# x by one transfer of whole rows, and the order of the weight loads around it, in an eight-core Mamba-2 and FFN layer

**Profiler page.** One profiled execution on the slowest core, in us unless ns is written; L12 is line 12 of the kernel. 1 busy time (PEld: TensorE's weight loads), 2 busy tenths in 40 slices (PEclk: granted clock), 3 DMA queues, 4 the chain that ended last, 5 costly groups with the idle time before them and its releaser, 6 DMA issues.

```text
span 512.3 us, 6908 instructions; the slowest of 8 cores (505.8 to 512.3 us)
## 1 busy us (share of the span) xinstructions
PE 477.9 (93%) x2433; PEld 371.8 (73%) x2433; DVE 355.1 (69%) x534; ACT 319.2 (62%) x549; POOL 309.7 (60%) x178
## 2 busy tenths in 40 slices
PE   1889789999999999999999999999999999886995
PEld 1778678878878888887888887788888778733542
DVE  2688478796766588767857696676688656974841
ACT  3766586868797687669677965796696653310110
POOL 1574577588949777875969595949768652200000
PEclk9999798999999999999999999999999999988999
DMA  7626485438846963776498669965864424457000
GB/s 190 182 83 185 157 277 178 134 115 255 292 145 201 314 228 137 253 267 207 159 318 288 221 189 305 316 217 211 289 225 173 166 79 162 146 166 264 2 0 20
DMA packets 35890, 98.87 MB, mean 193 GB/s; under 512 B 3728, under 2 KB 10256, under 8 KB 34832
## 3 DMA queue, kind: packets, MB, share of 16 engines
q1 hardware_dynamic: 35856, 98.43, 58.9%
HBM read 98.08 MB, written 0.33 MB: 192 GB/s over the span
## 4 chain that ended last, share of the span: by engine, by line
PE 74%; issue 11%; DVE 9%; ACT 3%; DMA 2%; POOL 1%; SPq 0%; POOLq 0%; DVEq 0%; ACTq 0%
PE bank L60 15%; PE bank L61 15%; PE bank L62 14%; PE bank L917 10%; PE bank L891 8%; PE bank L863 5%; PE bank L895 5%; DVE conv L494 3%; DMA attn<-in_xT 2%; PE bank L906 1%; DVE cT L494 1%; DVE attn L596 1%; DVE attn L519 1%; ACT conv L348 1%; PE bank L849 1%
## 5 line engine op out<-in xcount | busy, mean ns | idle before, releaser
L731 POOL TENSOR_TENSOR w_lo<-w_raw,w_hi 128x1024 fp32r<-128x1024 f32 x72 | 184.1, 2558 | 88.2 <-ACT w_hi L343 88.2
L60 PE MATMUL bank<-x_hi,w_hi 128*128 128x512 f32 (+1 forms) x324 | 133.9, 413 | 19.6 <-DVE x_lo L588 10.4
L494 DVE SCALAR_TENSOR_TENSOR conv<-bank,par,conv 128x511 f32<-128x511 f32 (+2 forms) x192 | 143.2, 746 | 10.7 <-ACT conv L348 6.1
L61 PE MATMUL bank<-x_lo,w_hi 128*128 128x512 f32 (+1 forms) x324 | 126.4, 390 | 0.0
L62 PE MATMUL bank<-x_hi,w_lo 128*128 128x512 f32 (+1 forms) x324 | 125.8, 388 | 0.0
L348 ACT ACTIVATE conv<-bank,par 128x512 f32<-128x512 f32 x64 | 49.4, 773 | 59.8 <-PE bank L62 59.8
L60 PEld LDWEIGHTS bank<-x_hi,w_hi 128*128 128x128 f32 x324 | 62.8, 194 | 32.5 <-issue 10.6
L736 POOL TENSOR_TENSOR f_raw<-f_raw 128x448 f32<-128x448 f32 x48 | 73.6, 1534 | 11.6 <-DMA f_raw<-in_w_ffn 11.5
L343 ACT ACTIVATE w_hi<-w_raw 128x1024 fp32r<-128x1024 f32 x72 | 75.5, 1049 | 3.9 <-DMA w_raw<-in_w_tiles 3.9
L534 DVE TENSOR_TENSOR x_tok<-bank,w_tab 128x512 f32<-128x512 f32 x64 | 43.9, 686 | 48.1 <-PE bank L863 48.0
L891 PEld LDWEIGHTS bank<-x_tok,attn 128*128 128x128 f32 x384 | 52.6, 191 | 29.0 <-issue 26.9
(11 more groups left out here) (125 smaller groups left out, 620.7 us busy)
## 6 DMA issues: line engine op xcount, KB each, us to landing
w_raw<-in_w_tiles SPq DMA_DIRECT2D x72, 512.0 KB, 5.0
f_raw<-in_w_ffn SPq DMA_DIRECT2D x48, 448.0 KB, 5.0
wo_raw<-in_w_out SPq DMA_DIRECT2D x58, 256.0 KB, 5.3
attn<-cum_rows SPq DMA_DIRECT2D x8, 1024.0 KB, 7.3
w_early<-in_w_ffn SPq DMA_DIRECT2D x4, 896.0 KB, 8.2
attn<-in_w_ffn SPq DMA_DIRECT2D x4, 896.0 KB, 13.8
w_middle<-in_w_ffn SPq DMA_DIRECT2D x2, 896.0 KB, 6.5
x_tok<-in_w_ffn SPq DMA_DIRECT2D x2, 896.0 KB, 8.1
```

The costliest lines, as they stand in the source:

```text
L60: nc.tensor.matmul(dst, st_hi, mv_hi, start=first, stop=False)
L61: nc.tensor.matmul(dst, st_hi, mv_lo, start=False, stop=False)
L494: return nc.vector.scalar_tensor_tensor(out=acc, in0=src[:, lo - d:lo - d + n], scalar=scale, in1=acc, op0=ALU.mult, op1=ALU.add)
L731: nc.gpsimd.tensor_tensor(w_lo[m % SPLIT][:, :], w_raw[m % RAW], w_hi[m % SPLIT][:, :].bitcast(F32), ALU.subtract).then_inc(w_lo_done, 1)
```

**Old kernel.**

- time, median of 3 runs: 516.66 us (514.37 to 517.43)
- profiled execution: 514.07 us, span of its slowest core 512.3 us
- spans of the 8 cores: 505.8 to 512.3 us
- TensorE busy: 477.9 us (93%)
- VectorE, ScalarE, GpSimd busy: 355.1, 319.2, 309.7 us
- weight tiles: 72 loads of 512.0 KB, median 5.0 us from issue to landing
- cumulative rows: 8 loads of 1024.0 KB, median 7.3 us
- x: 4 loads of 256.0 KB, median 9.0 us

**Reference program.**

```python
proj = jnp.einsum('bsd,ed->bse', x, in_proj_w)
gate, hBC, dt = proj[..., :INTER], proj[..., INTER:INTER + CONV_DIM], proj[..., INTER + CONV_DIM:]
hBC = silu(causal_conv4(hBC, conv_w) + conv_b)      # hs, B and C
dt = jnp.clip(jax.nn.softplus(dt + dt_bias), DT_MIN, DT_MAX)
A_cum = jnp.cumsum(dt * -jnp.exp(A_log), axis=-1)   # within a chunk of 128 tokens
...
Y = Y_diag + Y_off + hs * D
out = rmsnorm_by_group(Y * silu(gate)) * norm_w @ out_proj_w.T
x = layernorm(x + out)
x = layernorm(x + ffn(x))
```

**Modification.** x is loaded by one transfer instead of four quarters, with one semaphore. The load of tile 1 is issued right behind tile 0, and ScalarE splits tile 1 right behind tile 0. The load of tile 7 (the last B and C tile) is issued ahead of the first cumulative rows, and those of tiles 8 to 11 ahead of the second. The copy of the transposed sums on VectorE stands one place earlier, and the softplus steps on GpSimd stand one split later.

```diff
-        for k in range(KD):
-            sp.dma_start(xs[:, k, :], xT[:, k, :]).then_inc(ld_x[k], 16)
+        sp.dma_start(xs[:, :, :], xT).then_inc(ld_x, 16)
         load_w(0)
+        load_w(1)
         sp.dma_start(dtp[:, :], dt_par).then_inc(ld_dtp, 16)
         sp.dma_start(bcp[:, :, :, :], bc_par).then_inc(ld_bcp, 16)
         sp.dma_start(valid_b[:, :], valid.partition_broadcast(P)).then_inc(ld_valid, 16)
-        load_w(1)
         load_w(2)
...
         sp.wait_ge(st_cum, 16)
+        load_w(G - 1)
         sp.wait_ge(x_lo_done, KD)
         load_cum(0)
+        for m in range(G, G + RAW + 1):
+            load_w(m)
         sp.wait_ge(ln_done, 1)
         sp.wait_ge(ratio_done, 1)
         sp.wait_ge(pos_done, 1)
         load_cum(1)
-        for m in range(G - 1, G + RAW + 1):
-            load_w(m)
...
         for k in range(KD):
-            act.wait_ge(ld_x[k], 16)
+            if k == 0:
+                act.wait_ge(ld_x, 16)
             nc.scalar.activation(x_hi[:, k, :], xs[:, k, :], ACT.Copy).then_inc(x_hi_done, 1)
         split_hi(0)
+        split_hi(1)
...
         nc.scalar.activation(a_exp, dtp[:, 1:2], ACT.Exp).then_inc(a_exp_done, 1)
-        split_hi(1)
...
-            if m == 4:
-                dve.wait_ge(pe_tab2, 1)
-                nc.vector.tensor_copy(cum_t[:, :], ps_gate[:, 0:H]).then_inc(cum_t_done, 1)
...
             if m >= 1:
                 dots_masked(m - 1)
+            if m == 3:
+                dve.wait_ge(pe_tab2, 1)
+                nc.vector.tensor_copy(cum_t[:, :], ps_gate[:, 0:H]).then_inc(cum_t_done, 1)
...
             split_lo(m)
-            if m == 1:
+            if m == 2:
                 pool.wait_ge(ln_done, 1)
                 pool.wait_ge(ratio_done, 1)
                 nc.gpsimd.tensor_tensor(lnw, lnw, corr, ALU.subtract).then_inc(l1p_done, 1)
-            if m == 2:
                 pool.wait_ge(l1p_done, 1)
                 pool.wait_ge(pos_done, 1)
                 nc.gpsimd.tensor_tensor(lnw, lnw, pos, ALU.add).then_inc(sp_done, 1)
+            if m == 3:
                 pool.wait_ge(sp_done, 1)
```

More of the change, by code:

```diff
@@ L153, in build_all @@
     ld_f = [sem(f"ld_f{i}") for i in range(2)]
-    ld_x = [sem(f"ld_x{k}") for k in range(KD)]
     ld_cum = [sem(f"ld_cum{i}") for i in range(2)]
     ld_unit = [sem(f"ld_unit{i}") for i in range(NU // BURST)]
-    ld_wdt, ld_dtp, ld_par, ld_bcp, ld_d, ld_valid, ld_res, st_cum = sems(
-        "ld_wdt ld_dtp ld_par ld_bcp ld_d ld_valid ld_res st_cum")
+    ld_x, ld_wdt, ld_dtp, ld_par, ld_bcp, ld_d, ld_valid, ld_res, st_cum = sems(
+        "ld_x ld_wdt ld_dtp ld_par ld_bcp ld_d ld_valid ld_res st_cum")
     x_hi_done, x_lo_done, wdt_hi_done, wdt_lo_done, const_set, const_done = sems(
```

**Predicted.** Ahead of the steady loop, TensorE was taken to bound a unit once its operands come, with two supply gaps around it. Start 3, gap 2 and clock 3 us summed to 8 us: 508.6 us, range 503.5 to 514.5.

**Effect.** The kernel needs nearly the same time, 0.49% more.

The kernel became slower by half a per cent: the median is 518.4 us beside 516.1 us for the kernel before, and the ratio of the two is 1.0049 (95% interval 1.0031 to 1.0066). Ratios in this text leave out executions in which the cores of one die were disturbed; the medians of single runs do not, so where a ratio and a median seem to differ, the ratio decides.

A forecast was written before the change was run, and what follows sets the result against it.

The forecast's parts named there:

- GpSimd's chain for dt moves behind another split and takes part back: At the start: GpSimd's later dt steps give back part of the gain there, leaving 3 us; no size of its own.
- x in one transfer and two early tiles: At the start: x lands whole some 2 us sooner, two early tiles close most small waits; 3 us gained.
- The premise that TensorE bounds these units: Ahead of the steady loop: TensorE sets a unit's pace once its operands come; no size of its own.
- Tile 7 ahead of the cumulative rows: Later supply gap before the loop: of TensorE's 3.5 us idle, 1.5 us of wait returns; 2 us gained.
- The clock: Clock at 0.83 for 20 us ahead of the loop: 3.4 us of work not done; 3 us gained.
- A gain ahead of the loop reaches the end: Whole kernel: all 8 us lie on the path to the end, as the loop is TensorE's without slack.
- The strongest way to the other side: Before the loop: GpSimd waits as long for cumulative rows, loads behind x come late; +2 us, 518.5 us.

**Why the prediction was wrong.**

The forecast was 508.6 us, faster by 8 us; the kernel took 518.4 us, slower by a ratio of 1.0049 (1.0031 to 1.0066). Two things have to be told: why it lost about 2.5 us, and why none of the 8 us came.

**The main cause of the outcome.** The change moved GpSimd's three softplus steps one weight split later. One of them used to hold GpSimd until VectorE had finished the correction term (corr). Without that, GpSimd's split of a weight tile (2.4 us) runs beside short instructions of VectorE that read and write SBUF, and two of them that start inside it end only behind it: the multiplication of corr took 2.38 to 2.40 us on all eight cores (0.69 us before), and the addition of two chunk sums 2.36 to 2.37 us on three (0.16 us before). VectorE's chain of dt and convolutions sets the pace there: between 30 and 50 us TensorE was idle 2.2 us on five cores and 5.4 us on three, where it was idle 0.4 us before. The moved steps alone, put into the kernel before, gave a ratio of 1.0055 (1.0016 to 1.0094); the changed kernel with those steps put back took 515.31 us, ratio 0.9988 (0.9955 to 1.002); and with the steps left where the change put them and a wait of GpSimd added ahead of each of the two splits, it took 514.84 us, ratio 0.9969 (0.9939 to 1.0). The Trainium skill, page "SBUF — State Buffer", section "Who interferes with whom", says that a VectorE instruction with two SBUF inputs contends with a GpSimd instruction that reads SBUF, that one in a mode that uses both of its ports contends with GpSimd too, and that the second to issue is fully blocked. The traces agree: 0.05 us behind the split's start the addition takes 2.36 us, and ahead of it 0.16 us. VectorE's taps, which read PSUM and SBUF, kept their 0.75 us beside the splits.

**The step that failed.** The prediction named the move in half a sentence ("GpSimd's chain for dt moves behind another split and takes part back") and put no sum to it. It counted it as something that takes back a part of a gain of 3 us, and did not ask what the held GpSimd had kept apart. Alone, those steps cost about 2.8 us (ratio 1.0055). In the kernel before GpSimd was idle 1.97 us ahead of the subtraction (on the slowest core), and that was the stretch in which VectorE worked undisturbed.

**x in one transfer and two early tiles, 3 us expected: nothing.** The forecast had x landing whole some 2 us sooner, and it did: at 8.9 us in the median of the cores, before at 11.0 us. But before, the first quarter had been rounded while the others were on their way. Now ScalarE's four roundings begin at 8.9 us and end at 11.1 us, where they began at 6.9 us and ended at 11.6 us. So 0.5 us were left of the 2, the first dt matmuls lost their head start, and ScalarE read the product for dt at 15.9 us, before at 15.6 us. With x back in four transfers the changed kernel took 518.19 us, ratio 1.0038 (1.0014 to 1.0062), as good as the same. The premise that TensorE bounds these units was wrong too: the second and third unit's matmuls did start sooner (median 19.9 and 24.5 us, before 21.1 and 26.7 us), and the fourth started later (33.3 us, before 32.4 us). ScalarE rounds the fourth unit's tile only behind VectorE's first convolution, which began at 25.2 us, before at 23.1 us. Even with GpSimd's steps put back, the kernel with all the rest of the change entered the steady loop at 79.8 us in the mean, where the new order of the loads alone entered at 77.1 us. So the changes at the start gave no gain there either; which of them costs was not tested.

**Tile 7 ahead of the cumulative rows, 2 us expected: the mechanism was right, and the gain local.** With this part alone ScalarE's wait for the tile was gone on every core. TensorE's idle time from 50 to 80 us fell to 3.8 us on all cores, from 3.8 to 6.8 us before: by 2.4 us on the core that the forecast was read from, and by 1.3 us in the mean, as only some cores had waited (2.3 to 3.6 us on four, under 1 us on two, not at all on two). GpSimd did wait up to 2.2 us for the cumulative rows, and that did not come through to TensorE.

**The clock, 3 us expected: nothing in the changed kernel.** The half-clock stretches were not removed but moved: the clock was 0.83 from 50 to 70 us before, on the slowest core, and from 40 to 50 us after, where TensorE's 2.83 us of idle time ended at 45.16 us. Up to 80 us they added up to 4.6 us in the mean of the cores before and to 5.5 us after. The term was also sized from one core: there the stretch between 50 and 70 us was 6.8 us long, which is the 3.4 us of work that the forecast counted, and on six cores all stretches together were 3.4 us, half of that. The new order of the loads alone left 2.6 us in the mean, so the clock gave back about 1.0 us of work there. With the shorter idle time these cores entered the steady loop 2.8 us sooner in the mean, where the forecast had 2 + 3 = 5 us for the two terms.

**A gain ahead of the loop reaches the end: most of it did not.** The entries to the loop are means of the 8 cores in one execution of each kernel, and the ends are mean spans of the 8 cores over all executions that the ratios count (509.8 us in the kernel before). The new order of the loads alone entered 2.8 us sooner and ended 0.9 us sooner (508.9 us), and the slowest core, which is the time, gained nothing: ratio 0.9996 (0.9968 to 1.0024). The moved GpSimd steps alone entered 3.3 us later and ended 3.0 us later (512.8 us). So a loss went through whole and a lead only in part. That fits the changed kernel, which has both parts: it entered 1.3 us later and ended 2.4 us later (512.2 us). Where the lead goes is shown for one core. VectorE waited 5.23 us for cumulative rows at 327.58 us and began its subtraction 0.49 us behind a split of GpSimd; it took 4.07 us, and TensorE stood idle for 2.46 us behind it. The kernel before had a wait of 4.94 us at the same place, but its subtraction began 0.06 us ahead of the split and took 2.29 us. That the loop gives leads back through late rows and such meetings fits this, and is not proved: no run took them away.

**The strongest way to the other side** was sought in GpSimd's wait for the cumulative rows and in late loads, at 518.5 us. That the kernel took 518.4 us is chance. GpSimd's waits for the first rows did not come through to TensorE, the new order of the loads alone had a ratio of 0.9996, and the cause was another.

**What to carry to other kernels.**

Before moving work on GpSimd, look at what VectorE does in the time in which GpSimd waits: a wait that looks idle can be what keeps a 2.4 us instruction from starting ahead of a short one on the critical chain. If the instructions have to stand there, a wait of GpSimd for VectorE's result can keep them apart: here it held the first split back by 1.3 us (1.6 us on one core) and the second by 0.1 to 0.3 us, and saved 1.7 and up to 2.2 us of VectorE. And look at all the cores: with only the first wait, the addition began 0.07 us ahead of the split on one core and took 0.16 us, and began 0.04 to 0.05 us behind it on three and took 2.37 us.

**What the runs showed of the hardware.**

An addition of one element in each partition took 0.16 us or 2.36 us, and its place against another engine's instruction decides: in the kernel with only the moved steps it began 0.04 to 0.05 us after the split on six cores and took 2.36 to 2.38 us, and began 0.74 and 0.76 us ahead of it on two and took 0.16 us. A single-input maximum with zero, SBUF to SBUF, is hit too (2.61 us in place of 0.42 us). A reciprocal, also single-input and SBUF to SBUF, is not: it began 0.10 us behind a split on all cores of the kernel before and took 3.35 to 3.36 us, and 3.35 us in the changed kernel, where no split ran at its start. An instruction that had begun 0.42 us ahead of the split kept its time, and the split then took 2.51 us, where another in that core took 2.37 us. With longer instructions the order turns the cost round: a split that began 0.06 us behind a subtraction of VectorE of 2.29 us took 4.46 us, and such a subtraction that began 0.49 us behind a split took 4.07 us.
